# Products of the identity with itself put into TensorE's waits at the head and the tail of a transformer block

## The edit

Before certain stages TensorE multiplies the 128 x 128 identity in float32 with itself and writes the product to a part of `psS` that holds nothing at that time; nobody reads it. There are 10 such products ahead of the first transposes (from when the identity is made), 7 ahead of the first modulation columns, and 13 stages `k` of 4 each: four ahead of `TT`, two between `TT` and `qq`, five after the last `p` (output projection) of the tail, and two single ones later in the tail. That is 69 products in all. The lists of the other engines stay as they are.

```diff
+WARM_STAGES, WARM_PRODUCTS = 13, 4
...
-        "TTqqmrjVVossqssvqssTTvrvsvssVssvsvrssvvqswssvqsvvrsswvsVsvsswvrvswssvsqsvsvsqsvssvsTwssvwTswvrwv"
...
-        "grhhsvvsusvvsxdpvssgvsvuhvgsuhrvvssgsvvussvgsvusvvsdxvvhhgugdhuhgpugduxhhgugudhhgugudhhcdhhd"),
+        "kkkkTTkkqqmrjVVossqssvqssTTvrvsvssVssvsvrssvvqswssvqsvvrsswvsVsvsswvrvswssvsqsvsvsqsvssvsTwssvwT"
...
+        "udsvvsgrhhsvvsusvvsxdpvssgvsvuhvgsuhrvvssgsvvussvgsvusvvsdxvvhhgugdhuhgpkkkkkugdukxhhgugudkhhgug"
+        "udhhcdhhd"),
...
+    for i in range(WARM_STAGES):
+        add('pe', 0, 'warm', (i,))
...
         def _(pe):
+
+            def keep_warm(many):
+
+                for _ in range(many):
+                    nc.tensor.matmul(psS[:, 2, 0:P], ident[:, :], ident[:, :], start=True, stop=True)
+
+            def warm(n, i):
+                keep_warm(WARM_PRODUCTS)
+
             pe.wait_ge(consts_made, IDENT)
+            keep_warm(10)
             pe.wait_ge(cond_made, 2)
...
             pe.wait_ge(cond_made, 3)
+            keep_warm(7)
             pe.wait_ge(loaded["mod_cols"], 16)
```

More of the change, by code:

```diff
@@ L57 @@
     "pe": (
-        "TTqqmrjVVossqssvqssTTvrvsvssVssvsvrssvvqswssvqsvvrsswvsVsvsswvrvswssvsqsvsvsqsvssvsTwssvwTswvrwv"
-        "ssVVsvsqsvvssqwssvvswwwssvssvrspvvspssvsqsvssvsqsvssTxsvsvgurgvvssuTsgussgvvssVsvsvssuhssvxshvrv"
-        "sgvssqVssduhhvvsrqsdvvgsspssvuvsgrsvvsqsspussvvgrhusvvsqsshxsvvsguvrssvgdssvvusvvhhsgrssvvdssvvu"
-        "vssvgrssvvusvvxhshvsspvrvssguguvsdvvshvvhssgrussvvdgvssvhuvssvhxvvssgpvvrssuguvvssdhhvvssgudsvvs"
-        "grhhsvvsusvvsxdpvssgvsvuhvgsuhrvvssgsvvussvgsvusvvsdxvvhhgugdhuhgpugduxhhgugudhhgugudhhcdhhd"),
+        "kkkkTTkkqqmrjVVossqssvqssTTvrvsvssVssvsvrssvvqswssvqsvvrsswvsVsvsswvrvswssvsqsvsvsqsvssvsTwssvwT"
+        "swvrwvssVVsvsqsvvssqwssvvswwwssvssvrspvvspssvsqsvssvsqsvssTxsvsvgurgvvssuTsgussgvvssVsvsvssuhssv"
+        "xshvrvsgvssqVssduhhvvsrqsdvvgsspssvuvsgrsvvsqsspussvvgrhusvvsqsshxsvvsguvrssvgdssvvusvvhhsgrssvv"
+        "dssvvuvssvgrssvvusvvxhshvsspvrvssguguvsdvvshvvhssgrussvvdgvssvhuvssvhxvvssgpvvrssuguvvssdhhvvssg"
+        "udsvvsgrhhsvvsusvvsxdpvssgvsvuhvgsuhrvvssgsvvussvgsvusvvsdxvvhhgugdhuhgpkkkkkugdukxhhgugudkhhgug"
+        "udhhcdhhd"),
     "act": (
@@ L673, in adaln_block @@
         ORDER = {use: i for i, use in enumerate(USES)}
-        SETUP = ("late_consts", "late_places", "split_attn", "mod_cols", "mod_rows", "rows_T", "w_proj",
+        SETUP = ("warm", "late_consts", "late_places", "split_attn", "mod_cols", "mod_rows", "rows_T", "w_proj",
                  "late_loads", "load_down", "store_rows", "w_scale", "w_abs", "w_round", "w_T", "w_fix", "check", "flag")
@@ L1913, in check @@
                                  ).then_inc(fine_counted, 1)
-            stages = {"check": check, "mod_rows": mod_rows, "w_proj": w_proj_, "rows_T": rows_T, "w_T": w_T, "h_T": h_T, "qk": qk, "v": v,
+            stages = {"check": check, "warm": warm, "mod_rows": mod_rows, "w_proj": w_proj_, "rows_T": rows_T, "w_T": w_T, "h_T": h_T, "qk": qk, "v": v,
                       "scores": scores, "values": values, "proj": proj, "xq_T": xq_T, "gate": gate, "up": up,
```

## The program it belongs to

```python
mod = (_silu(L0_c) @ L0_wmod).reshape(L0_c.shape[0], 6, 1, -1)
sa, ca, ga, sb, cb, gb = (mod[:, 0], mod[:, 1], mod[:, 2], mod[:, 3], mod[:, 4], mod[:, 5])
ga = (2 * (ga >= 0) - 1) * jnp.maximum(jnp.abs(ga), 0.25)      # gb likewise
h = _layernorm(x, axis=-1) * (1 + ca) + sa
x = x + ga * _L0_attn_ref(h, w_attn, b_attn, w_proj, b_proj)   # 16 heads of 16, causal softmax
h = _layernorm(x, axis=-1) * (1 + cb) + sb
x = x + gb * _L0_ffn_ref(h, w_gate, w_up, w_down)              # 704 hidden
# _L0_ffn_ref: silu(gate) * up, then down; each linear has both its operands rounded to FP4
#              with one scale (largest value / 6) for each 16 values
return x
```

## The kernel as it stood

| | |
|---|---|
| median of 3 runs | 392.71 us (392.55 to 392.76) |
| span of the profiled execution, slowest core | 389.7 us (cores: 386.6 to 389.7 us) |
| TensorE busy | 339.5 us, 87% |
| VectorE busy | 276.3 us, 71% |
| ScalarE busy | 253.3 us, 65% |
| mean granted TensorE clock of the cores | 0.964 to 0.974 |

### Profiler output for the unedited kernel

One profiled execution on the slowest core, in us unless ns is written; L12 is line 12 of the kernel. 1 busy time (PEld: TensorE's weight loads), 2 busy tenths in 40 slices (PEclk: granted clock), 3 DMA queues, 4 the chain that ended last, 5 costly groups with the idle time before them and its releaser, 6 DMA issues. The chain is left out here.

```text
span 389.7 us, 7802 instructions; the slowest of 8 cores (386.6 to 389.7 us)
## 1 busy us (share of the span) xinstructions
PE 339.5 (87%) x2591; PEld 227.5 (58%) x2591; DVE 276.3 (71%) x542; ACT 253.3 (65%) x390; POOL 205.9 (53%) x323
## 2 busy tenths in 40 slices
PE   0579989899999999999999999799999989768881
PEld 0559444444535474577657757576767657667650
DVE  4442359867966876564897949886989898689850
ACT  1433978999998998866768777378557684223220
POOL 8301644604143618673896596766666747462710
PEclk9996989999999999999999999999999999989996
DMA  6926244574363040236124422002002001100001
GB/s 174 299 75 140 62 131 95 113 191 85 115 156 94 12 109 3 50 64 149 46 61 100 104 62 49 9 4 61 5 4 76 3 9 33 32 1 28 2 29 34
DMA packets 27573, 27.95 MB, mean 72 GB/s; under 512 B 8678, under 2 KB 19588, under 8 KB 27524
## 3 DMA queue, kind: packets, MB, share of 16 engines
q1 hardware_dynamic: 27524, 27.36, 28.3%
HBM read 10.30 MB, written 2.11 MB: 32 GB/s over the span
## 5 line engine op out<-in xcount | busy, mean ns | idle before, releaser
L1279 ACT ACTIVATE prob<-psS 128x1024 f32<-128x1024 f32 (+2 forms) x160 | 146.1, 941 | 39.0 <-PE psY L1815 23.9
L1093 POOL TENSOR_SCALAR_AFFINE_SELECT prob<-prob 128x128 f32<-128x128 f32 (+1 forms) x176 | 64.5, 394 | 69.0 <-ACT prob L1279 68.4
L1752 PE MATMUL psW<-wgu,xqT 128*128 128x352 f32 x384 | 75.1, 339 | 11.1 <-DVE hqT L1602 5.0
L1815 PE MATMUL psY<-prob,v_ones 128*17 128x256 f32 (+1 forms) x960 | 79.9, 427 | 5.5 <-POOL prob L1093 5.0
L1752 PEld LDWEIGHTS psW<-wgu,xqT 128*128 128x128 f32 x384 | 61.8, 191 | 22.2 <-issue 10.5
L1795 PE MATMUL psS<-qst,kst 64*128 64x256 f32 (+1 forms) x480 | 67.2, 361 | 2.1 <-ACT prob L1279 1.1
L1795 PEld LDWEIGHTS psS<-qst,kst 64*128 64x128 f32 x480 | 37.3, 186 | 46.8 <-issue 27.5
L1815 PEld LDWEIGHTS psY<-prob,v_ones 128*17 128x17 f32 x960 | 18.6, 96 | 35.1 <-POOL prob L1093 13.1
L854 DVE SCALAR_TENSOR_TENSOR arena<-step,arena 128x704 f32<-128x704 bf16 (+1 forms) x22 | 25.4, 1155 | 10.1 <-ACT step L849 9.8
L1752 PE MATMUL psW<-hT,wqkv 128*128 128x512 f32 x96 | 28.8, 441 | 2.8 <-DVE hT L1478 2.8
L1150 POOL TENSOR_TENSOR arena<-arena,h_scales 128x64 f32<-128x64 f32 (+1 forms) x30 | 27.6, 919 | 2.4
(11 more groups left out here) (150 smaller groups left out, 507.7 us busy)
## 6 DMA issues: line engine op xcount, KB each, us to landing
kst<-parts_k SPq DMA_DIRECT2D x48, 128.0 KB, 2.4
qst<-parts_q SPq DMA_DIRECT2D x48, 128.0 KB, 2.5
x_norm<-x SPq DMA_DIRECT2D x4, 512.0 KB, 5.8
x_res<-x SPq DMA_DIRECT2D x8, 256.0 KB, 2.8
out<-x_res SPq DMA_DIRECT2D x8, 256.0 KB, 2.2
y_all<-y_raw SPq DMA_DIRECT2D x48, 32.0 KB
prob<-w_mod SPq DMA_DIRECT2D x1, 1024.0 KB, 13.1
rows<-mod_dram SPq DMA_DIRECT2D x4, 256.0 KB, 4.3
```

What stands on the lines that cost most here:

```text
L1093: ins = nc.gpsimd.affine_select(out=tile, in_=tile, compare_op=ALU.is_ge, fill=0.0, base=0, pattern=[[0, places], [1, P]], channel_multipl ...
L1279: nc.scalar.activation(weights(n, sg, g, kb, r), score_banks(n, sg, g, kb, r), ACT.Exp, scale=D ** -0.5).then_inc(exped, 1)
L1752: last = nc.tensor.matmul(out_ap, *((a, w) if weight_moves else (w, a)), start=(i == 0), stop=(i == len(todo) - 1))
L1815: last = nc.tensor.matmul(psY[j * M:j * M + D + 1, off:off + w], v_ones[:, kb, g * GH + j, :], weights(n, sg, g, kb, r)[:, t, i * w:(i + 1 ...
```

## Forecast, written ahead of the run

TensorE was taken to bound the head and VectorE's chain the gate and up stretch of the tail. Head -2.1 - 0.4 + 0.5 = -2.0 us, tail -1.0: 392.7 - 2.0 - 1.0 = 389.7 us, range 387.3 to 392.6.

## On the chip

The edit cost 0.63% of the run time.

The kernel became slower: 394.3 us median of 7 runs against 392.55 us for the kernel before on the same chip, a ratio of 1.0063 with a 95% interval of 1.0034 to 1.0092, or +2.5 us (+1.3 to +3.6). The profiled execution spans 392.4 us on its slowest core, against 389.7 us before.

The account below looks back on a forecast made before the run.

Parts of the forecast that it names:

- full pace from 10.0 us on: Head: seven products, the columns (1.9 us) and sixteen more reach from 10.0 to about 18.1 us; 0.5 us is lost.
- the gap: Head, ahead of the first transposes: they could start at 17.62 us, so the new products must fit before that.
- the slow case: Head: engine still slow at 10 us, transposes start near 22.5 us, 4 us regained, about 393.7 us; chance of slower 0.11.
- 0.4 forecast: Head, the first four transposes: kept fast by the new products, they save about 0.4 us.
- 2.1 forecast: Head, q and k: twelve products at 0.28 us each take 3.3 us instead of 5.46, saving 2.1 us.
- no gain to v: Head, v: the clock probably still drops behind the thin products, so v keeps its 5.36 us.
- A shift in the head: Head to end: all of the head's -2.0 us is let through, since TensorE is the busiest engine.
- The tail: Gate and up take about 2.3 instead of 3.54 us; VectorE's standstills of 0.66 + 0.41 us on TensorE give about 1 us.
- the single warm stages: Later in the tail: these warm products lie in waits; no gain or loss was counted for them.

## Afterwards

### Why the prediction was wrong

**The main cause.** The forecast was 389.7 us, and the change took 394.3 us. It made the kernel slower because sixteen of the added products stand right ahead of the first transposes, behind seven more ahead of the modulation columns, and on most cores all of them run at half pace: on the slowest core they and the columns between them fill 10.0 to 23.0 us, while before the change the transposes started at 16.0 to 17.6 us. Taking the sixteen out and leaving the other 53 turns 394.3 us into 389.26 us, which is faster than before (ratio 0.9918, 0.9890 to 0.9946). Taking out the seven alone also ends the slowdown (390.75 us, ratio 0.9973, 0.9952 to 0.9995). With all the head's products out and the tail's kept, the kernel took 391.43 us (ratio 0.9976), so the tail's products are not the cause.

**The step that failed: full pace from 10.0 us on.** The prediction let seven products, the modulation columns and the sixteen "reach from 10.0 to about 18.1 us", which takes the engine to be fast at 10.0 us. It was slow there on all eight cores. The first ten products took 4.0 to 4.6 us from 1.74 us on; then the engine waited 3 us for the biases. At half pace each of the two rows of a product takes 0.24 us, at full pace 0.12. The seven took 3.0 to 3.4 us (1.9 us expected), the columns 3.41 us on six cores (1.9 expected), the sixteen 6.0 to 6.7 us on those six (about 4.3 expected). The transposes started at 21.8 to 23.0 us on them, not at 18.1. The granted clock on the slowest core shows the same; the columns of the view are the stretch in us and its length, busy time of TensorE, its weight loads, VectorE, ScalarE and GpSimd (in brackets the number of instructions), then the granted clock, and last what the DMA engines did:

```profile
8.00:10.00 2.00, 0.29 (x2) 0.29 (x2) 0.72 (x1) 0.00 (x0) 1.58 (x1) 0.73 0.97 331
10.00:13.00 3.00, 3.00 (x15) 2.98 (x15) 2.11 (x11) 1.36 (x3) 0.43 (x1) 0.50 1.05 287
13.00:16.00 3.00, 3.00 (x16) 3.00 (x16) 0.00 (x0) 2.52 (x6) 2.53 (x8) 0.50 0.94 301
...
19.00:22.00 3.00, 3.00 (x16) 3.00 (x16) 0.00 (x0) 0.00 (x0) 0.00 (x0) 0.50 0.78 244
22.00:23.00 1.00, 1.00 (x8) 1.00 (x8) 0.00 (x0) 0.00 (x0) 0.00 (x0) 0.71 0.04 11
```

By this record the clock fell to its lower level, 1.2 GHz, in the wait that ended at 9.7 us, and it came back to 2.4 GHz only after 22 us, with the engine busy all the while. The Trainium skill, in "TensorE: Matmul & The Clock Gate" under "What's actually happening", says that the lower clock is the default, that activity ends it, and that the number of slow matmuls at the start of one and the same kernel differs from run to run. The trace agrees, from core to core: two of eight cores were at full pace in time and had the first scores at 35.3 and 35.7 us, the six others at 38.6 to 41.4 us. A test with eight products in the wait before 9.7 us, in place of the seven behind it, had the columns at full pace on six of eight cores (1.95 us) and took 0.9937 of the time before. So the step was wrong about this change, not about what the engine can do.

**A second miss: the gap was read from one core.** The prediction took 17.62 us as the time at which the transposes could start. That is the row of the slowest core. On six of eight cores they started at 16.0 us before. TensorE's wait ahead of them was thus 2.45 us on most cores and not 4.03 us, so the sixteen would have been too many there even at full pace (3.82 us).

**An average core doesn't set the time.** The metric is the slowest of eight cores. Where the clock rises at a time that differs from core to core, a change that gains 3.2 us on one core and loses 4.3 us on another (cores 1 and 4, first scores against their own before) is a loss. The prediction reckoned one core through and put the slow case beside it with a chance of 0.11, at 393.7 us and transposes at 22.5 us. That case is what happened: 394.3 us and 21.8 to 23.0 us. The mechanism in it was right and its size partly luck: on the slowest core the transposes came 5.4 us late and not 5, since the sixteen took 6.7 us and not 5.5, and the core won back 2.9 us by the first scores where 4 were reckoned for the whole kernel.

**What held.** Once the clock is up behind the added products, the work behind them is at full pace: on all eight cores the transposes took 1.04 us (1.97 before), which brought q and k 0.5 us nearer to them (0.4 forecast), and q and k took 3.03 us, 2.4 us less than the 5.46 us of the slowest core before (2.1 forecast). The prediction let the clock fall again behind them and gave no gain to v. On four cores, the slowest among them, no gain is what came: there it is 11.2 us from the modulation rows to the first scores, as before. On the other four the clock fell only in v, and the stretch took 9.6 us, a gain of 1.6 us that was not counted. A shift in the head does pass through to the end nearly in full: from the first scores to the end of a core's span it is 349.4 to 352.7 us in every core of both kernels.

**The tail: right size by luck, wrong reason.** The forecast was 1.0 us, as VectorE's standstills of 0.66 and 0.41 us would vanish. The kernel with the tail's products alone gained 0.9 us (0.1 to 1.7; ratio 0.9976, 0.9956 to 0.9997), but those pieces of the chain did not vanish. The chain after, on the slowest core:

```profile
353.62 0.06 DVE arena L848
353.69 0.66 issue
354.34 0.03 DVE arena L1584
354.37 0.41 issue
354.78 0.26 DVE tanh_g L1573
```

Gate and up took 2.15 us there instead of 3.54, and VectorE went on at its own rate: it had been busy through those pieces, its timeline has no idle time in them, and they are no waits for TensorE. On the core that set the time before, the tail is not shorter at all: from the last output projection to the end of the last down products it is 43.2 us on the slowest core, before and after. Five other cores of the kernel before did get shorter up to the last down products. They had a second fall of the clock, which the row from the slowest core didn't show. Core 0 before, the timeline and then the granted clock of the same stretch:

```profile
362.61 0.88 PE L1865 MATMUL psW<-ident,arena 128*128 128x128 f32 x6 [1.31 <-POOL arena L1150]
363.79 5.64 PE L1752 MATMUL psW<-wgu,xqT 128*128 128x352 f32 x24 [0.30 <-DVE dn_gated L1610]
```

```profile
363.00:364.00 1.00, 0.70 (x6) 0.49 (x5) 0.96 (x4) 0.80 (x2) 0.28 (x1) 0.90 0.00 0
364.00:365.00 1.00, 1.00 (x4) 1.00 (x5) 0.97 (x2) 0.37 (x1) 0.92 (x2) 0.50 0.06 16
365.00:366.00 1.00, 1.00 (x5) 1.00 (x5) 1.00 (x2) 0.09 (x1) 0.44 (x1) 0.50 0.00 0
```

Here the 24 products took 5.64 us. With the tail's products in, they take 4.39 us, and from the output projection to the start of the last down products it is 40.2 us on all eight cores; before it was 40.2 us on three of them and 41.4 us on five. That the 0.9 us come from there is likely and not shown: the one profiled execution with the tail's products alone spans 389.5 us, against 389.7 us before, and on two of its cores the last down products are 1.7 us longer (see the last section). The prediction gave nothing to the single warm stages there. Whether it is they or the twenty products further ahead that keep the clock up was not tried.

### What to carry to other kernels

Work that keeps TensorE's clock up has to be free at half pace too: count it at the slow duration (here 0.48 us a product, not 0.24), and put it where the engine would wait even then. Before trusting a gap, read its width and the engine's pace on all cores, for the slowest of them sets the time, and the page shows only one. Ahead of work whose operands are ready the warm-up here cost more than it gave: the transposes at half pace lost 0.9 us, and the sixteen products that sped them up cost 5.7 us by the ratios. Without the sixteen, q and k were still fast (3.04 us on the slowest core), behind the eight products in the wait between. The two best kernels, the one without the sixteen (389.26 us) and the one with eight products in the earlier wait in place of the seven (389.97 us), were not tried together.

### What the runs showed of the hardware

- The granted clock in the record can't be trusted at the start. Core 1 of the changed kernel shows full clock while fourteen rows of the seven products took 3.35 us, 0.24 us each, against 0.12 us at full pace:

```profile
10.00:12.00 2.00, 2.00 (x10) 1.99 (x10) 1.73 (x9) 0.00 (x0) 0.00 (x0) 1.00 1.02 328
12.00:14.00 2.00, 2.00 (x12) 2.00 (x11) 0.38 (x5) 1.85 (x5) 1.35 (x3) 1.00 0.94 251
```

  The duration of a known product is the better clock. The Trainium skill warns of it in "TensorE: Matmul & The Clock Gate", under "Seeing it yourself": the clock events in a trace can be unreliable and want a cross-check. The trace agrees.
- The clock can fall while TensorE counts as busy. In the kernel with eight products in the wait before 9.7 us and none of the seven, core 0 had the clock at 1.00 until 12 us and at 0.50 from 13 to 15 us, in the middle of the sixteen products; just before lay a wait of 1.27 us and 1.95 us of two-column products.
- The last down products took 4.71 us instead of 3.02 on 12 of 40 cores of the change and the four variants of it that keep its tail's products (eight cores each), and on none of the eight cores of the kernel before, each in one profiled execution. The granted clock was 0.50 there from 381 to 384 us (core 3 of the change). The waits around it are the same in both kernels (0.65 and 0.68 us); why the clock falls on some cores is open.
